# A two-tile mixer and six-block MLP on eight cores: a new front with circular sums, plain fp32 downs for the first tiles, and a third place for raw w1

## The chip, the cores and the metric

The kernel runs on the 8 cores of one Trainium2 chip, every core on its own rows of the input and with its own copy of the weights' stream. The time is that of the slowest core in microseconds (us) of device time, the median of 3 runs. A profile of one execution lists every instruction on the engines: PE (TensorE matmuls; PEld is its weight load), DVE (VectorE), ACT (ScalarE), POOL (GpSimd) and SP, which issues the transfers.

## What is computed

The reference, cut to what matters (b batch, h head, i and j the 8 rows of a head, l position):

```python
def xattn(k, v, q, ssm_kernel, D):         # k = v = ctx, q = layernorm(x)
    kv = einsum('bhil,bhjl->bijhl', k, v)
    y = causal_convolution(kv, ssm_kernel)  # written with an FFT, length L = 512
    out = y + kv * D
    return einsum('bijhl,bhil->bjhl', out, q)

x = x + tanh(g_xattn) * xattn(ctx, ctx, layernorm(x), ssm_kernel, D)
z = layernorm(x)
for i in range(6):
    z = gelu(z @ W1[i].T + B1[i]) @ W2[i].T + B2[i] + z   # 512 -> 2048 -> 512
    if i < 5: z = layernorm(z) * LN_G[i] + LN_B[i]
x = x + tanh(g_ffn) * z
```

All is float32. x and ctx are 8 x 256 x 512, so a core has 256 rows.

## The kernel before

A core holds its rows as two tiles of 128, A and B, and four heads (two in A, two in B).

**The front** makes the mixer. `turn_context` transposes ctx on PE, `spread_context` copies it to `cT`. The products of each row with its neighbours 0 to 4 further on round the circle of 8 (`near_pairs`, `far_pairs`: 4 x 64 + 32 = 288 columns) are convolved on PE with the matrix of taps `lags`, in `conv(T, h, lt)`. The taps come by four transfers, and `add_skip(h)` adds D on the diagonal, for which it waits for `lags` of that head and, for the first head, for the small transfer of `skip_sb`. Meanwhile `first_stats` (DVE) and `first_rstd` (POOL) give the first norm, ACT applies it, `turn_q` transposes it. A head's four positions are two pieces, which makes 8 units: `products(unit)` on DVE multiplies the convolved pairs in PSUM with q. As a pair (row, row + d) serves both its rows, each of the two positions of a unit takes three multiplications of 256, 192 and 64 columns; the rows of the second wrap past 8, so a line is 11 long and not 8. `add_up(unit)` sums the 8 terms, on POOL as three halving additions (704, 352, 176 columns), on DVE as one `tensor_reduce`; `fold` then adds the 3 columns that went past 8 back to the first ones, and a copy takes the rest over. `turn_out(T)`, `add_mix(T)` and `norm(0, T)` follow, and `turn(0, T)` gives the MLP its transposed input.

**The MLP** has, per block L, 16 tiles of the hidden width. The first K of them (7 in block 0, 3 later) go up with plain fp32 matmuls from raw w1, tile by tile and first for A, then for B (`who` is A or B; 4 matmuls of 128 columns each, L554). The others go up for both at once from split weights (hi and lo parts in fp32r, 12 matmuls of 256 columns, L566 to L568). Each down, for one tile and one of A and B, is three fp32r matmuls of 512 columns (L581 to L583) with hi and lo of h and of w2. ACT writes the hi part and the full value of the gelu (L689, L690), DVE or POOL subtracts (`hidden_lo`, L385); weights are split by ACT (`split_hi`, L674) and DVE, two early pieces by POOL (`split_lo`, L370). A profile record of PE is one pass; a plain fp32 matmul makes two.

**The order** on PE is written out by `steps(L)`. In block 0 it is seven ups of A, with downs four behind, then `turn(0, B)` (L532), seven ups of B, the nine for both, and the remaining downs; `turn(L + 1, A)` comes before the last two downs of B. The splits hang on the units by the tables FIRST_SPLITS and LATER_SPLITS.

**Transfers** all go through SP's queue in one order, 1 MB for four tiles of w1 or w2. Raw w1 and w2 have two places each, and a load waits until its place has been used (ups of B, or the split). `load_vectors(L)` brings gamma, beta and b2 (256 KB each). POOL's `residual(L, X)` makes z and its bias ready in `base`, in the last block with the gate and y1 as well; it first adds b2 to `vec_beta` (L803).

Some lines of the code before, of the transfers and of the first work of PE:

```python
for T in range(NT):
    sp.dma_start(ca[:, T, :], ctx_in[T]).then_inc(dma_c[T], 16)
    if T == 0:
        load_lags(0)
    sp.dma_start(y1[:, T, :], x[T]).then_inc(dma_x[T], 16)
    if T == 0:
        load_lags(1)
```

## Time and profile before

| what | value |
|---|---|
| median of 3 runs (lowest, highest) | 341.95 us (341.94, 342.2) |
| the profiled execution's own time | 341.98 us |
| its span on the slowest core (core 4) | 339.0 us |
| spans of the eight cores | 336.1 to 339.0 us |
| mean granted TensorE clock of core 4 | 0.973 |
| PE busy, share of the span | 94% |
| DVE, ACT, POOL | 70%, 57%, 31% |
| moved by DMA | 57.56 MB, mean 170 GB/s |

The span runs from the first to the last instruction of one core; what lies around it is 3.0 us. PE is busy nearly throughout, but the average hides stages: the first 60 us look otherwise than the rest. Times in the rows are from the span's start.

### The profile page before, as it was taken

Reading aid. Unit: us, or ns where it says so; the run is one execution under the profiler, and the core shown is the slowest. Engines: PE = TensorE matmul, PEld = TensorE weight load, DVE = VectorE, ACT = ScalarE, POOL = GpSimd, SP = SyncE. Lnnn points to the kernel's source line nnn. Section 1 sums busy time; section 2 is a strip of 40 time slices with the busy share of each in tenths; the row PEclk is TensorE's granted clock in tenths of the full one; section 3 lists DMA queues with packets and bytes.
Section 4 is the critical chain, followed back from the end, with each engine's and each line's share of the span. In section 5 each row is a group of like instructions: output and inputs, shape, how many; then the busy total and the mean of one; then the engine's idle time right before and its main releaser. Section 6 shows DMA issues by size and latency. Waiting matters only on the chain.

```text
span 339.0 us, 5455 instructions; the slowest of 8 cores (336.1 to 339.0 us)
## 1 busy us (share of the span) xinstructions
PE 317.0 (94%) x1984; PEld 278.6 (82%) x1984; DVE 237.4 (70%) x389; ACT 193.0 (57%) x380; POOL 104.8 (31%) x119
## 2 busy tenths in 40 slices
PE   5596867999999999999999999999999999998995
PEld 5374667989888899889999889998898998897984
DVE  3669997786467969369974579773599754799411
ACT  3056041687527959059884179781499750797420
POOL 3478473400019300048000084000390000794000
PEclk9599895999999999999999999999999999999999
DMA  7991003477951599703799205998137894065001
GB/s 146 308 261 70 1 0 124 132 228 263 262 204 29 208 276 309 260 7 126 249 296 338 80 10 207 257 326 241 49 126 245 270 313 135 0 219 155 2 0 62
DMA packets 11289, 57.56 MB, mean 170 GB/s; under 512 B 1792, under 2 KB 1792, under 8 KB 5120
## 3 DMA queue, kind: packets, MB, share of 16 engines
q1 hardware_dynamic: 11232, 57.22, 53.3%
q8 instruction: 16, 0.26, 0.3%
q0 software_dynamic: 32, 0.00, 0.3%
q14 instruction: 9, 0.07, 0.1%
HBM read 56.70 MB, written 0.52 MB: 169 GB/s over the span
## 4 chain that ended last, share of the span: by engine, by line
PE 81%; DVE 9%; DMA 4%; issue 2%; POOL 1%; ACT 1%; POOLq 0%; DVEq 0%
PE ps L581 13%; PE ps L583 12%; PE ps L582 12%; PE ps L554 10%; PE ps L566 10%; PE ps L567 9%; PE ps L568 9%; PE ps L508 3%; DMA skip_sb<-skip 3%; DVE summed L898 2%; DMA w_raw<-w 2%; PE ps L532 1%; DVE w_lo L370 1%; DVE prod L883 1%; DVE prod L886 1%
## 5 line engine op out<-in xcount | busy, mean ns | idle before, releaser
L566 PE MATMUL ps<-xT_hi,w_hi 128*128 128x256 f32 x296 | 82.6, 279 | 1.5 <-DVE w_lo L370 1.1
L567 PE MATMUL ps<-xT_lo,w_hi 128*128 128x256 f32 x296 | 82.0, 277 | 0.0
L568 PE MATMUL ps<-xT_hi,w_lo 128*128 128x256 f32 x296 | 82.0, 277 | 0.0
L689 ACT ACTIVATE h_hi<-ps,b 128x256 fp32r<-128x256 f32 (+1 forms) x118 | 51.8, 439 | 51.0 <-PE ps L568 28.4
L566 PEld LDWEIGHTS ps<-xT_hi,w_hi 128*128 128x128 f32 x296 | 55.6, 188 | 6.9 <-issue 3.9
L777 POOL TENSOR_SCALAR var_eps<-mv 128x1 f32<-128x1 f32 x12 | 3.5, 291 | 185.1 <-DVE mv L931 185.1
L370 DVE TENSOR_TENSOR w_lo<-w_raw,w_hi 128x1024 fp32r<-128x1024 f32 x40 | 55.2, 1381 | 6.7 <-ACT w_hi L674 6.0
L567 PEld LDWEIGHTS ps<-xT_lo,w_hi 128*128 128x128 f32 x296 | 55.7, 188 | 2.6
L568 PEld LDWEIGHTS ps<-xT_hi,w_lo 128*128 128x128 f32 x296 | 55.6, 188 | 0.0
L385 DVE TENSOR_TENSOR h_lo<-ps,h_hi 128x256 fp32r<-128x256 f32 (+1 forms) x101 | 37.9, 379 | 22.9 <-ACT ps L690 22.8
L554 PEld LDWEIGHTS ps<-xT_full,w_raw 128*128 128x128 f32 x352 | 43.3, 197 | 3.6 <-issue 1.7
L554 PE MATMUL ps<-xT_full,w_raw 128*128 128x128 f32 x352 | 44.4, 283 | 0.4 <-DVE prod L890 0.4
L674 ACT ACTIVATE w_hi<-w_raw 128x1024 fp32r<-128x1024 f32 x40 | 42.8, 1071 | 2.4 <-DMA w_raw<-w 2.4
L690 ACT ACTIVATE ps<-ps,b 128x256 f32<-128x256 f32 (+1 forms) x101 | 42.8, 423 | 0.0
L581 PE MATMUL ps<-w_hi_a,h_hi 128*128 128x512 f32 x96 | 40.5, 422 | 0.9 <-DVE h_lo L385 0.9
L581 PE MATMUL ps<-w_hi_b,h_hi 128*128 128x512 f32 x96 | 38.2, 398 | 0.0
L582 PE MATMUL ps<-w_lo_a,h_hi 128*128 128x512 f32 x96 | 38.2, 398 | 0.0
L583 PE MATMUL ps<-w_hi_a,h_lo 128*128 128x512 f32 x96 | 38.0, 396 | 0.0
L583 PE MATMUL ps<-w_hi_b,h_lo 128*128 128x512 f32 x96 | 37.8, 393 | 0.0
L582 PE MATMUL ps<-w_lo_b,h_hi 128*128 128x512 f32 x96 | 37.5, 391 | 0.0
L370 DVE TENSOR_TENSOR w_lo_b<-w_raw,w_hi_b 128x1024 fp32r<-128x1024 f32 x24 | 30.4, 1266 | 9.0 <-ACT w_hi_b L674 8.4
L370 DVE TENSOR_TENSOR w_lo_a<-w_raw,w_hi_a 128x1024 fp32r<-128x1024 f32 x22 | 31.4, 1429 | 4.1 <-ACT w_hi_a L674 3.7
(91 smaller groups left out, 463.7 us busy)
## 6 DMA issues: line engine op xcount, KB each, us to landing
w_raw<-w SPq DMA_DIRECT2D x48, 1024.0 KB, 7.7
vec_b<-bias SPq DMA_DIRECT2D x6, 256.0 KB, 11.6
vec_gamma<-gamma SPq DMA_DIRECT2D x5, 256.0 KB, 9.0
vec_beta<-beta SPq DMA_DIRECT2D x5, 256.0 KB, 9.6
lags<-taps SPq DMA_DIRECT2D x4, 256.0 KB, 8.4
ca<-ctx_in SPq DMA_DIRECT2D x2, 256.0 KB, 6.1
y<-x SPq DMA_DIRECT2D x2, 256.0 KB, 8.3
mixed_out<-base SPq DMA_DIRECT2D x2, 256.0 KB, 2.1
```

What stands on the lines that cost most here:

```text
L370: eng.tensor_tensor(flat(lo), flat(raw), flat(hi).bitcast(F32), ALU.subtract).then_inc(w_lo_ready[split_engine(item)], 1)
L385: eng.tensor_tensor(h_lo[:, t, c], full, h_hi[:, t, c].bitcast(F32), ALU.subtract).then_inc(h_ready[lo_engine(L, t, who)], 1)
L554: last = pe.matmul(ps[:, bank, 0:P], w1_raw[:, (t // 4) % 2, t % 4, c * P:(c + 1) * P], xT_full[:, c, cols(who)], start=(c == 0), stop=(c ...
L566: pe.matmul(acc_h, hi, xT_hi[:, c, :], start=(c == 0), stop=False)
L567: pe.matmul(acc_h, hi, xT_lo[:, c, :], start=False, stop=False)
L568: last = pe.matmul(acc_h, lo, xT_hi[:, c, :], start=False, stop=(c == LC - 1))
L581: pe.matmul(acc, h_hi[:, t, rows], hi, start=(t == 0), stop=False)
L582: pe.matmul(acc, h_hi[:, t, rows], lo, start=False, stop=False)
L583: pe.matmul(acc, h_lo[:, t, rows], hi, start=False, stop=(t == NH - 1)).then_inc(down_done, 1)
L674: act.activation(flat(hi), flat(raw), ACT.Copy).then_inc(w_hi_ready, 1)
L689: act.activation(h_hi[:, t, c], source, ACT.Gelu, bias=bias)
L690: act.activation(into, source, ACT.Gelu, bias=bias).then_inc(gelu_done, 1)
```

## The change

It does these things:

1. **Circular sums.** The products of the partner row are written where they belong in the circle of 8, for which each distance d takes two small multiplications (columns that do not wrap, and those that do), each for both positions of the unit. A unit takes 10 multiplications on DVE in place of 6. A line is 8 long, `add_up` has 512, 256 and 128 columns, `fold`, the copies and the clearing of `prod` are gone, and the last addition writes `mixT`. DVE too adds by halving. Units 0, 2, 4, 6 are summed by POOL, 1, 3, 5, 7 by DVE; the units' banks in PSUM are a table.
2. **Order of the front.** x of A comes ahead of the first lags, and ctx and x of B ahead of the second; `skip_sb` is issued by ACT. Of `first_rstd` POOL keeps the power, DVE does the rest. `turn_out(A)` comes after the first piece of B's second head.
3. **Fillers.** 9 fillers (128-column matmuls with the identity) instead of 5 ahead of the first transposes, 18 instead of 3 behind them, 8 ahead of `turn(0, A)` and 4 behind it.
4. **Plain downs.** A's first seven tiles of block 0 go down with one fp32 matmul of 512 columns from raw w2 and the full gelu: no hi or lo part, one gelu instead of two. Their order is new, B's downs in block 0 lag by four.
5. **Splits.** All lo parts are DVE's; three of the early ones move behind B's units.
6. **Third place for raw w1**, whose first load waits for y1 of B; loads in the order in which places come free, so the vectors come behind one more load of w1.
7. **POOL.** b2 is added to `vec_beta` between the two powers of a norm, and in the last block gate and y1 come behind both residuals. The chain of `norm` uses `tensor_scalar` in place of `scalar_tensor_tensor`.

```diff
+            order += [("up", t, A) for t in range(4)]
+            order += [("down", 0, A), ("up", 4, A), ("up", 5, A), ("down", 1, A), ("mix_out", 0, B), ("up", 6, A)]
+            order += [("down", t, A) for t in range(2, K - after_turn)]
...
-    SUMMED_BY = ("pool", "pool", "dve", "dve", "pool", "dve", "pool", "dve")
+    SUMMED_BY = ("pool", "dve", "pool", "dve", "pool", "dve", "pool", "dve")
+    Y_BANKS = (0, 2, 6, 0, 4, 2, 0, 4)
...
+    FIRST_SPLITS = {(B, 1): [("w1", 3)], (B, 4): [("w1", 4)], (B, 6): [("w2", 4)], (BOTH, 7): [("w1", 5)],
+                    (BOTH, 8): [("w2", 5)], (BOTH, 9): [("w1", 6)], (BOTH, 10): [("w2", 6)],
+                    (BOTH, 11): [("w1", 7), ("w2", 7)]}
+    EARLY_LO = {(B, 0): [("w2", 0, 1)], (B, 2): [("w2", 0, 2)], (B, 3): [("w2", 0, 3)]}
...
+            def down_plain(L, t, X):
+                pe.wait_ge(gelu_done, up_no[L, t, X])
+                pe.wait_ge(dma_w2[(t // 4) % 2], 16 * (2 * L + t // 8 + 1))
+                pe.matmul(ps[:, ACC_BANKS[X], :], h_full[:, full_slot[L, t, X], :], w2_raw[:, (t // 4) % 2, t % 4, :],
+                          start=(t == 0), stop=False).then_inc(down_done, 1)
...
+                for d in range(1, ND):
+                    for into, first, count in ((d, 0, R - d), (0, R - d, d)):
+                        last = dve.tensor_tensor(free_view(prod, at + (ND + d) * ROW + into,
+                                                           [[NB * R, 2], [R, NB], [1, count]]),
+                                                 bank_view(bank, d * NB * R + first, [[512, 2], [R, NB], [1, count]]),
+                                                 free_view(qT, q0 + first, [[q_step, 2], [WRAP, NB], [1, count]]),
+                                                 ALU.mult)
...
+            sp.dma_start(ca[:, A, :], ctx_in[A]).then_inc(dma_c[A], 16)
+            sp.dma_start(y1[:, A, :], x[A]).then_inc(dma_x[A], 16)
+            load_lags(0)
+            sp.dma_start(ca[:, B, :], ctx_in[B]).then_inc(dma_c[B], 16)
+            sp.dma_start(y1[:, B, :], x[B]).then_inc(dma_x[B], 16)
+            load_lags(1)
...
             for L in range(NL):
                 load_w2(L, 2)
-                if L == 0:
-                    load_w2(L, 3)
-                load_w1(L, 2)
                 load_w1(L, 3)
-                if L:
-                    load_w2(L, 3)
+                load_w2(L, 3)
                 if L < NL - 1:
+                    load_w1(L + 1, 0)
                     load_w2(L + 1, 0)
-                    load_w1(L + 1, 0)
                     load_w1(L + 1, 1)
                     load_w2(L + 1, 1)
+                    load_w1(L + 1, 2)
                     load_vectors(L + 1)
...
             keep_warm(5)
+            keep_warm(4)
             turn_context(A)
-            keep_warm(3)
+            keep_warm(18)
             conv(A, 0, 0)
-            conv(A, 0, 3)
-            turn_q(A)
+            conv(A, 0, 3, before_last=lambda: turn_q(A))
...
+            for L in range(1, NL):
+                variance_power(L, A)
+                pool.wait_ge(dma_vec, 16 + 48 * L)
+                link(pool.tensor_tensor(vec_beta, vec_beta, vec_b2[:], ALU.add))
+                variance_power(L, B)
```

The order of DVE in the front after the change, in words: stats of A, far pairs and first near pairs, `add_skip(0)`, two near pairs, rest of A's norm, last near pairs, stats of B, pairs of head 1, rest of B's norm, skips 1 and 2, products 0, skip 3, product 1, add 1, products 2 and 3, add 3, product 4, `add_mix(A)`, stats, product 5, rest of the norm, add 5, products 6 and 7, add 7, one split, `add_mix(B)`, norm of B.

## Rows read from the trace of the kernel before

**Rows 1.** Windows of core 4: us, busy (instructions), PEclk, DMA share, GB/s

```profile
12.40:42.70 30.30, 26.40 (x100) 19.37 (x100) 26.23 (x69) 10.70 (x21) 19.84 (x28) 0.87 0.47 143
42.70:62.00 19.30, 14.82 (x86) 13.34 (x87) 16.15 (x26) 5.93 (x17) 12.70 (x14) 0.82 0.20 59
62.00:97.70 35.70, 34.92 (x236) 31.55 (x235) 23.84 (x36) 22.65 (x45) 2.16 (x4) 1.00 0.80 256
97.70:335.60 237.90, 236.23 (x1547) 209.97 (x1545) 166.10 (x252) 150.14 (x292) 65.16 (x57) 1.00 0.53 170
```

**Rows 2.** Waits from 0 to 76 us: total, times, longest

```profile
PE ps L520 <- DVE mixT L906: 6.6, 2, 4.4
...
DVE prod L883 <- ACT qT L632: 2.5, 1, 2.5
```

**Rows 3.** Timeline of the start, core 4: start, duration, engine, line

```profile
1.69 2.50 PE L588 MATMUL ps<-ident 128*128 128x128 f32 x10 [1.69 <-POOL ident L817]
1.93 0.76 POOL L821 DMA_DIRECT2D skip_sb<-skip  x1
...
8.08 0.69 DVE L858 BATCH_NORM_STATS2 st<-y 128x6 f32<-128x512 f32 x1 [4.28 <-DMA y<-x]
...
11.41 0.35 DVE L868 SCALAR_TENSOR_TENSOR lags<-anti,skip_sb,lags 128x128 f32<-128x128 f32 x1 [2.42 <-DMA skip_sb<-skip]
...
12.45 4.78 PE L508 MATMUL ps<-pairs,lags 128*128 128x288 f32 x10 [6.12 <-DVE pairs L351]
13.22 0.69 DVE L858 BATCH_NORM_STATS2 st<-y 128x6 f32<-128x512 f32 x1
...
18.66 0.43 DVE L883 TENSOR_TENSOR prod<-ps,qT 128x256 f32<-128x256 f32 x1 [2.49 <-ACT qT L632]
```

**Rows 4.** Window in which the clock rises: us, PEclk, DMA share, GB/s

```profile
16.50:17.00 0.50, 0.78 1.01 292
```

**Rows 5.** Timeline of core 7, the first skip added

```profile
9.24 0.35 DVE L868 SCALAR_TENSOR_TENSOR lags<-anti,skip_sb,lags 128x128 f32<-128x128 f32 x1
```

**Rows 6.** Timeline of DVE, half a unit of products and the next's start

```profile
33.53 0.41 DVE L883 TENSOR_TENSOR prod<-ps,qT 128x256 f32<-128x256 f32 x1
33.86 0.34 DVE L886 TENSOR_TENSOR prod<-ps,qT 128x192 f32<-128x192 f32 x1
34.13 0.21 DVE L890 TENSOR_TENSOR prod<-ps,qT 128x64 f32<-128x64 f32 x1
34.26 0.41 DVE L883 TENSOR_TENSOR prod<-ps,qT 128x256 f32<-128x256 f32 x1
```

**Rows 7.** Timeline, POOL and DVE both reading SBUF

```profile
46.87 2.36 POOL L370 TENSOR_TENSOR w_lo_a<-w_raw,w_hi_a 128x1024 fp32r<-128x1024 f32 x1
46.90 2.40 DVE L909 COPY mixT<-summed 128x80 f32<-128x80 f32 x1
```

**Rows 8.** Timeline, A's first normed rows and matmuls of each kind

```profile
23.29 5.02 PE L508 MATMUL ps<-pairs,lags 128*128 128x288 f32 x20
...
40.33 0.86 DVE L940 TENSOR_SCALAR xn<-y,mv,ln 128x512 f32<-128x512 f32 x1
...
59.44 0.40 PE L581 MATMUL ps<-w_hi_a,h_hi 128*128 128x512 f32 x1
59.67 0.39 PE L582 MATMUL ps<-w_lo_a,h_hi 128*128 128x512 f32 x1
...
61.97 3.73 PE L554 MATMUL ps<-xT_full,w_raw 128*128 128x128 f32 x32
```

**Rows 9.** Later blocks: landing and issue of a vector, B's norm, a stall

```profile
vec_b<-bias SPq DMA_DIRECT2D x6, 256.0 KB, 11.6
...
271.26 0.67 SPq L421 DMA_DIRECT2D vec_b<-bias  x1
...
290.25 0.16 DVE L937 SCALAR_TENSOR_TENSOR ln<-mv,ln 128x1 f32<-128x1 f32 x1 [0.80 <-POOL ln L778]
...
306.42 0.47 PE L581 MATMUL ps<-w_hi_a,h_hi 128*128 128x512 f32 x1 [0.93 <-DVE h_lo L385]
```

More of the change, by code:

```diff
@@ L155, in mixer_mlp_kernel, with plain_down @@
     w1_items = [s for s in hi_no if s[0] == "w1"]
+    for item in EARLY_SPLITS[:1] + [s for L in range(NL) for t, who in units(L) for s in lo_behind(L, t, who)]:
+        lo_no[item] = len(lo_no) + 1
+    def plain_down(L, t, X):
+        return L == 0 and X == A and t < plain(0)
     def lo_engine(L, t, who):
[L159 removed]
+        return "pool" if who == A and t > 0 else "dve"
     h_no, h_count = {}, {"pool": 0, "dve": 0}
```

329 lines of the change are left out of this document (157 added, 172 removed).

## The prediction, made before the changed kernel was run

> **What bounds the kernel now.** I read the windows of the slowest core first, cut where the first ups of A and of B and the turn of block 1 lie. From 97.7 us on PE is busy for 236.2 of 237.9 us, and in the third stretch for 34.9 of 35.7 [rows 1]: there PE is the bound, and an edit pays only by what it takes out of PE's queue or out of a stall. The first 62 us are different. PE is busy for 26.4 of 30.3 and 14.8 of 19.3 us, and its mean granted clock is 0.87 and 0.82 [rows 1]: idle, and slow after having been idle. Then the waits: PE stands 6.6 us for `mixT`, which DVE folds [rows 2]. Last the timeline, which shows the chain itself: the skip transfer issued at 1.93, the first skip added at 11.41, the first convolution at 12.45, q, the first product at 18.66, and then DVE without a gap up to A's normed rows, 41.2 (40.33 + 0.86) [rows 3, 8]. So the time is the front's chain up to B's first up at 61.97 [rows 8], plus a PE-bound rest of 277.0 us to the span's end. That chain runs through DVE, with PE only from 42.7.
>
> **The start (edits 2 and 3).** The first convolution needs lags of head 0 and the skip. The third 256 KB transfer had landed by 8.0, when stats of A began [rows 3]; in the new order the lags are third, so 8.0 for them. The skip on POOL's queue was used at 11.41 on core 4, but by 9.24 on core 7 [rows 3, 5], so it isn't bound to the bytes ahead of it. Issued by ACT at about 2.3, it lands between 3 and 11.8 (the same 9.4 from issue to use); I take up to 8.0. PE then gives the later date. Ten filler passes took 2.50, so nine fillers are 4.2 to 4.5 us from 1.69 [rows 3]. That is the rate of the 1.2 GHz level though the row says 1.00: ten passes of the convolution took 4.78 from 12.45, twenty took 5.02 later, and the clock rose at about 16.6, PE having worked since 12.45 [rows 3, 4, 8]. With work from 1.69 on I take it as up by about 6, an estimate from that one rise. Transposes to 6.6, 18 fillers at 0.22 give 10.6; cold they would be 8 us, 14.6. So the first convolution comes at 10.6 instead of 12.45, and at full clock.
>
> DVE, however, decides when products start. x of B lands one place earlier, by a 256 KB transfer at some 300 GB/s, 0.9: 12.3 instead of at most 13.2. From there to the first product DVE had 18.66 - 2.5 (its wait for q) - 13.2 = 3.0 us of work [rows 2, 3]. One skip less (-0.3), the four small operations of B's norm (+0.8, at the 0.16 to 0.21 of the nearest short rows [rows 6, 9]) and 0.5 for sharing with POOL's pairs: 4.0. First product at 16.3, which is 2.4 earlier. q is ready by then: convolution from 10.6, four of its matmuls at 0.5, then turn and copy, 1.5.
>
> **DVE's chain to A's normed rows (edit 1).** A position took 0.73 for 256, 192 and 64 columns, start to start 0.33, 0.27, 0.13 [rows 6]; that is 65 ns and 1.04 ns per column. A unit now is 2 x (0.33 + 0.13) = 0.92 and six small ones of 112, 16, 96, 32, 80 and 48 columns, by that line 0.79: 1.71 in all. If each costs the 0.21 of the 64-column row, 1.28, it is 2.2. I take 1.8. A sum on DVE is 512, 256 and 128 columns, by the same slope from the row of 256 at 0.41 (0.68, 0.41, 0.28) 1.4 with hand-offs. While POOL works, a DVE operation on SBUF can stand: the copy of 80 columns took 2.40, just as long as POOL's subtraction beside it [rows 7]. POOL's operations here are at most 1.2 (its 704-column addition cut to 512 columns), so each of DVE's sums pays 0 to 2.5; I take 1.0. From the first product to A's normed rows: six units 10.8, two sums 2 x 2.45 = 4.9, a skip 0.3, `add_mix` with stats 1.7 (0.68 by the slope, 0.69 [rows 3], two short ones), the rest of the norm 1.6 (three short ones, 0.6 for 512 columns, 0.4 for POOL beside them): 19.3, ending at 35.6. The folds and copies cost nothing any more. Before it was 41.2.
>
> Here the trace carries a rule of the Trainium skill (GPSIMD Engine Reference, Specifications): POOL's way into SBUF is shared with VectorE, with contention when a DVE instruction has two SBUF inputs. By that rule the change is dubious, since it replaces a reduction with one input by additions with two; the 2.40 us copy agrees that waits of a whole POOL operation occur.
>
> **A's ups and plain downs (edit 4).** Turn and copy bring A's first up to 36.8 instead of 42.7. An up is 8 passes of the 32 in 3.58 to 3.73, 0.9 us [rows 8]. The plain down of 512 columns isn't in the trace; by the convolution, 288 columns in 0.50, it is 0.89, by the ups, 128 in 0.225, 0.90; the old one is 3 x 0.23 = 0.69 [rows 8]. So PE pays 0.2 x 7 = 1.4 us, and in return nothing waits for lo parts: seven second gelus and POOL's seven subtractions go, all hidden work. PE from A's first up: 7 x 0.9 + 6 x 0.89 + two turns 0.9 + one more down 0.9 = 13.4, ending at 50.2 as B's first up. DVE's chain for B runs beside it: from 35.6, a sum 1.45, two units 3.6, a sum 2.45, a split 1.2 make 44.3; PE reaches `turn_out(B)` after six ups and two downs at 44.0. Then mix and stats 1.7, POOL's power 0.9 (DVE stood 0.80 for it in a later norm [rows 9]), norm 1.2: 48.1, and PE comes to the turn at 48.9. Both chains agree within 0.8, so neither alone can be shortened further. B's first up: 50.2 against 61.97, **11.8 earlier**. PE is idle there for about 1 us at most, so I expect its clock to stay up.
>
> **The rest of block 0 (edits 5 and 6).** PE's work is the same 35 us. Three early splits move to DVE behind B's ups: its work for B's first five tiles is, by the slope, 5 x 0.28 for the subtractions of 128 columns, 0.68 for 512, and 5 x 1.2 for splits of 1024: 8.1, started near 51 plus what POOL holds it up, against need at about 60.7, when PE has done six more ups and four downs and comes to tile 8. The cover is 0.5 to 1 us. w1's third load is issued when y1 of B is there, 45, and needed at 60; w2's third at 54.4, landing at 60 to 62. I put stalls equal to the 0.8 us that this stretch has now [rows 1]. If the cover is gone it costs as much as it is short, up to 1.5.
>
> **Later blocks (edits 6 and 7).** In block 5 PE stalls 0.9 while POOL's residuals slow DVE [rows 9]; with one POOL addition gone from there, -0.8. The addition of b2 now runs beside the chain of A's norm, which was alone. `tensor_scalar` under POOL took 0.86 for 512 columns in one row, where the slope above gives 0.6 [rows 6, 8]: from 0 to 0.3, or 1.28 if it is held for the whole addition. PE waits for the turn, so this counts five times: +1.0 taken (0 to 6.4).
>
> **Sum.** 339.0 - 11.8 - 0.8 + 1.0 + 0.4 for new hand-offs (four of 0.1) = 327.8; with the 3.0 around the span **330.8 us**. The profiled execution (341.98) stands 0.03 over the median of 341.95, so that is also the forecast for the median.
>
> **Rivals.**
>
> *The skip lands no earlier* (chance 0.20). 9.4 us after an issue at 2.3 is 11.7. DVE stands at `add_skip(0)`, and behind it are all pairs, A's and B's norm and so the products: 12.1 plus its work of 6.3 is 18.4 instead of 16.3. For it speaks core 4's row, against it core 7's [rows 3, 5]. Time 332.9. The Trainium skill (DMA: Bandwidth & Descriptors, Issuing engines are not separate DMA queues) says that another issuing engine saves only issue time, and would have the skip land so; the 2 us between cores show that bytes ahead aren't all.
>
> *DVE becomes longer* (0.18): small products at 0.21 and whole POOL operations in front of each of its sums. 8 x 0.4 + 3 x 0.6 = 5.0 more: 335.8. It decides from 0.8 us, as the two chains leave no more slack. Against it: the 64-column row starts its follower after 0.13 [rows 6].
>
> *The ends are kinder* (0.10): units at 1.71, sums free of POOL, no cost at the norms. DVE gains about 3 but PE, from 36.8, only what comes before it, so 2 us: 328.5.
>
> *Slower than before: the vectors come late* (0.04). POOL now stands at their transfer between the two powers of a norm, with B's power behind it, then B's turn and all of PE. Issued at 271.26, landing 11.6 later at 282.9, behind one more megabyte (3.2 at 320 GB/s) 286.1, and 1.28 for the addition: 287.4. B's power was ready at 290.2 [rows 9], so POOL began it 0.9 earlier, at 289.3, and 1.9 us are left. Each us beyond costs 1 in each of five blocks. To lose 11 us they must land 4.1 later. Price at 4.5 late: 343.8.
>
> *The change does nothing* (0.02): PE starts earlier but waits for w1 and w2 from then on, 342. Speaks against it that the DMA queues are at 0.20 from 42.7 to 62 [rows 1].
>
> **Chances and range.** The forecast, 330.8 with its own range 329.2 to 332.2, has 0.46. A difference under 0.2% (0.7 us) is about what a measurement of this kernel can't tell from none. Faster 0.94 (forecast and three rivals), same 0.02, slower 0.04. The range reaches over the kind end and the longer DVE: 328.0 to 336.5.
>
> **What would show it.** First convolution at 10.6 with the clock at 1.00 from 6 on; first product at 16.3; a unit of products of 1.8; A's normed rows at 35.6; A's first up at 36.8, B's at 50.2, the turn of block 1 at 86; plain down passes 0.45 apart; POOL never waiting for a vector. Wrong it would be by a skip after 9, a clock at 0.50 after 12, `add_up` rows on DVE over 1 us each, or a gap over 1 us in front of the third w2 split.

## The result and the profile after

The changed kernel takes 337.79 us (median of four runs, 337.68 to 339.92) where the kernel before, run beside it, takes 342.07: a ratio of 0.9882, 95% interval 0.9846 to 0.9917. It is faster, by 4.3 us or 1.2% and not by the 11.1 us forecast, and lies 1.3 us above the range. The profiled execution took 337.87 us with a span of 336.1; its slowest core is core 2, the other spans are 331.4 to 335.9.

The same windows as in [rows 1], for core 2 of the changed kernel: us, busy time (instructions) of PE, PEld, DVE, ACT and POOL, PEclk, DMA share, GB/s.

```profile
12.40:42.70 30.30, 29.44 (x170) 24.56 (x169) 27.23 (x108) 12.36 (x23) 16.67 (x25) 1.00 0.46 139
42.70:62.00 19.30, 19.30 (x123) 15.24 (x122) 11.76 (x23) 9.24 (x23) 3.65 (x4) 1.00 0.47 145
62.00:97.70 35.70, 32.61 (x190) 27.71 (x189) 22.67 (x39) 18.98 (x39) 5.55 (x9) 0.95 0.72 240
97.70:335.60 237.90, 231.09 (x1499) 203.75 (x1497) 164.90 (x240) 147.14 (x281) 50.47 (x51) 1.00 0.49 166
```

The first two stretches are what was wanted: PE busy, clock 1.00 for 0.87 and 0.82. But in the third PE is now idle for 3.1 us instead of 0.8 and slower for a while, and in the last for 6.8 instead of 1.7. The rows of the start, which answer to [rows 3, 8] (start, duration, engine, line):

```profile
8.24 0.34 DVE L902 SCALAR_TENSOR_TENSOR lags<-anti,skip_sb,lags 128x128 f32<-128x128 f32 x1
10.82 2.11 PE L526 MATMUL ps<-pairs,lags 128*128 128x288 f32 x8
14.30 0.42 DVE L918 TENSOR_TENSOR prod<-ps,qT 128x256 f32<-128x256 f32 x1 [0.31 <-ACT qT L663]
33.81 0.91 DVE L970 TENSOR_SCALAR xn<-y,mv,ln 128x512 f32<-128x512 f32 x1
36.31 3.81 PE L572 MATMUL ps<-xT_full,w_raw 128*128 128x128 f32 x32
44.79 3.60 PE L593 MATMUL ps<-w_raw,h_full 128*128 128x512 f32 x8
49.80 4.37 PE L572 MATMUL ps<-xT_full,w_raw 128*128 128x128 f32 x37
```

B's first up is at 49.80: 12.2 us earlier than before. After that, A's statistics at the turn of block 1 and of block 5 date the rest. First the kernel before (core 4), then the changed one (core 2):

```profile
94.36 0.69 DVE L930 BATCH_NORM_STATS2 st<-base 128x6 f32<-128x512 f32 x1
282.40 0.69 DVE L930 BATCH_NORM_STATS2 st<-base 128x6 f32<-128x512 f32 x1
```

```profile
86.39 0.69 DVE L960 BATCH_NORM_STATS2 st<-base 128x6 f32<-128x512 f32 x1
278.96 0.69 DVE L960 BATCH_NORM_STATS2 st<-base 128x6 f32<-128x512 f32 x1
```

Of 12.2 us only 8.0 are left at 86.39: **block 0 loses 4.2**. Four blocks take 192.57 us instead of 188.04, and from 278.96 to the end it is 57.1 instead of 56.6: **the later blocks lose 5.1**. 12.2 - 4.2 - 5.1 is the 2.9 by which the span is shorter (339.0 to 336.1). The rest of this text is mostly about those two losses.

**Block 0.** ACT splits w2(1,0) into hi and lo for the next block ahead of the gelus of the last tiles. Its load is issued at 66.39 and it has landed 8.4 us later. ACT and DVE wait, the gelu and its lo part stand behind them, and PE waits 2.81 for `h_lo`. On core 3 of the same execution the load goes out at 64.11, is used at 71.68, and PE waits 1.12. The timelines of SP, ACT and PE on core 2, then on core 3 (waits in brackets):

```profile
66.39 0.33 SPq L431 DMA_DIRECT2D w_raw<-w  x1
74.76 1.06 ACT L708 ACTIVATE w_hi_a<-w_raw 128x1024 fp32r<-128x1024 f32 x1 [2.80 <-DMA w_raw<-w]
77.56 0.47 PE L609 MATMUL ps<-w_hi_b,h_hi 128*128 128x512 f32 x1 [2.81 <-DVE h_lo L402]
```

```profile
64.11 0.33 SPq L431 DMA_DIRECT2D w_raw<-w  x1
71.68 1.06 ACT L708 ACTIVATE w_hi_a<-w_raw 128x1024 fp32r<-128x1024 f32 x1 [1.77 <-DMA w_raw<-w]
74.48 0.47 PE L609 MATMUL ps<-w_hi_b,h_hi 128*128 128x512 f32 x1 [1.12 <-DVE h_lo L402]
```

The windows that follow, of core 2 and then of core 4, where PE waited 2.58 at the same place:

```profile
74.00:78.00 4.00, 1.19 (x9) 0.98 (x8) 2.04 (x3) 3.24 (x6) 0.00 (x0) 1.00 1.00 352
78.00:82.00 4.00, 4.00 (x19) 3.61 (x18) 3.01 (x5) 2.68 (x6) 0.00 (x0) 0.59 1.03 309
```

```profile
78.00:82.00 4.00, 4.00 (x25) 3.52 (x24) 3.18 (x5) 2.82 (x6) 0.00 (x0) 1.00 1.03 344
```

After its idle 2.8 of 4 us core 2's clock falls to 0.59 for the next 4 us, most of the way to the lower level of 1.2 GHz. That costs another 1.6 us. But cores 4 and 0, after waits of 2.58 and 2.60, stay at 1.00, and core 4's span is only 0.2 shorter (335.9): the fall of the clock is part of core 2's account, but the time would be nearly the same without it. A's first statistics of block 1 stand at 81.75, 82.36 and 82.51 on cores 3, 5 and 1, whose longest wait is 1.1 to 1.2 us, and at 84.44 to 86.39 on the five cores that wait 2.3 to 2.8. The forecast amounts to 94.36 - 11.8 = 82.6. So up to here it holds on three cores and fails on five, and the time is that of the slowest. For core 2 the loss is 2.3 of more idle time plus 1.7 of clock (1.64 and 0.08 in two windows), 4.0 of 4.2.

**The later blocks.** Around the turn of block 2, DVE and POOL. Before:

```profile
143.36 0.16 DVE L937 SCALAR_TENSOR_TENSOR ln<-mv,ln 128x1 f32<-128x1 f32 x1 [0.99 <-POOL ln L778]
...
143.99 0.55 DVE L940 TENSOR_SCALAR xn<-base,mv,ln 128x512 f32<-128x512 f32 x1
...
149.94 0.55 DVE L940 TENSOR_SCALAR xn<-base,mv,ln 128x512 f32<-128x512 f32 x1
...
154.78 1.79 DVE L370 TENSOR_TENSOR w_lo<-w_raw,w_hi 128x1024 fp32r<-128x1024 f32 x1 [0.23 <-ACT w_hi L674]
```

After:

```profile
136.39 1.29 POOL L866 TENSOR_TENSOR vec_both<-vec_both,vec_b 128x512 f32<-128x512 f32 x1
136.45 0.27 DVE L967 TENSOR_SCALAR ln<-ln,var_eps 128x1 f32<-128x1 f32 x1 [0.99 <-POOL ln L808]
137.20 0.76 DVE L970 TENSOR_SCALAR xn<-base,mv,ln 128x512 f32<-128x512 f32 x1
143.53 0.68 DVE L970 TENSOR_SCALAR xn<-base,mv,ln 128x512 f32<-128x512 f32 x1
145.60 1.64 DVE L982 TENSOR_TENSOR xT_lo<-xT_full,xT_hi 128x512 fp32r<-128x512 f32 x1
147.63 1.30 DVE L982 TENSOR_TENSOR xT_lo<-xT_full,xT_hi 128x512 fp32r<-128x512 f32 x1
148.46 1.63 POOL L831 TENSOR_TENSOR base<-base,vec_both 128x512 f32<-128x512 f32 x1
148.85 2.31 DVE L387 TENSOR_TENSOR w_lo<-w_raw,w_hi 128x1024 fp32r<-128x1024 f32 x1
151.32 0.36 PE L584 MATMUL ps<-xT_hi,w_hi 128*128 128x256 f32 x1 [0.58 <-DVE w_lo L387]
```

From the end of the wait for POOL's power to the end of A's normed rows it is 1.51 us instead of 1.18, for B 1.43 instead of 1.20, and PE now waits 0.58 for the third split of w1. Together 1.14; the block period, the mean of four blocks, grew from 47.01 to 48.14, by 1.13. The third split can be read as an arrest: POOL's addition ends at 150.09, and the split ends 1.07 later, which is about its undisturbed 1.21. DVE seems to work only once POOL's operation is over.

One loss isn't on core 2. POOL's addition of b2 stands for its transfer at the turn of block 1 on the seven other cores, 0.2 to 4.6 us, and on some at a later turn too. Where it then starts together with A's normed rows, these are held until it is nearly over, and PE waits for them: on core 4 0.87 us there and 0.50 at a later turn. DVE and POOL of core 4:

```profile
87.59 1.59 DVE L970 TENSOR_SCALAR xn<-base,mv,ln 128x512 f32<-128x512 f32 x1
87.62 1.28 POOL L866 TENSOR_TENSOR vec_both<-vec_both,vec_b 128x512 f32<-128x512 f32 x1 [0.82 <-DMA vec_b<-bias]
```

### The profile page after: what moved, and what is told of

Read it like the earlier page. It is cut to its first block, busy times and chain, and to the rows that moved or that the text cites. A ratio compares the mean times of both kernels' runs of the same rounds, so it can differ in the third digit from the quotient of the medians.

```text
span 336.1 us, 5570 instructions; the slowest of 8 cores (331.4 to 336.1 us)
## 1 busy us (share of the span) xinstructions
PE 323.2 (96%) x2039; PEld 281.7 (84%) x2039; DVE 232.0 (69%) x425; ACT 191.3 (57%) x369; POOL 79.2 (24%) x100
## 4 chain that ended last, share of the span: by engine, by line
PE 75%; DVE 15%; DMA 5%; ACT 2%; issue 1%; POOL 1%; POOLq 0%; SPq 0%
PE ps L609 10%; PE ps L611 10%; PE ps L610 10%; PE ps L584 8%; PE ps L572 8%; PE ps L585 8%; PE ps L586 8%; PE ps L526 5%; DMA w_raw<-w 5%; DVE w_lo L387 4%; PE ps L616 3%; PE ps L550 2%; DVE xT_lo L982 2%; PE ps L593 2%; DVE w_lo_a L387 2%
## 5 line engine op out<-in xcount | busy, mean ns | idle before, releaser
L728 ACT ACTIVATE h_hi<-ps,b 128x256 fp32r<-128x256 f32 (+1 forms) x111 | 49.0, 442 | 47.8 <-PE ps L586 36.0
L807 POOL TENSOR_SCALAR var_eps<-mv 128x1 f32<-128x1 f32 x12 | 2.6, 217 | 203.1 <-DVE mv L961 203.1
L387 DVE TENSOR_TENSOR w_lo<-w_raw,w_hi 128x1024 fp32r<-128x1024 f32 x26 | 35.6, 1371 | 3.5 <-ACT w_hi L708 2.8
L609 PE MATMUL ps<-w_hi_a,h_hi 128*128 128x512 f32 x89 | 37.2, 418 | 0.3 <-DVE h_lo L402 0.3
L387 DVE TENSOR_TENSOR w_lo_a<-w_raw,w_hi_a 128x1024 fp32r<-128x1024 f32 x24 | 29.8, 1240 | 8.1 <-ACT w_hi_a L708 8.0
L610 PE MATMUL ps<-w_lo_a,h_hi 128*128 128x512 f32 x89 | 35.2, 395 | 0.0
L611 PE MATMUL ps<-w_hi_a,h_lo 128*128 128x512 f32 x89 | 35.0, 394 | 0.0
L741 ACT ACTIVATE xT_full<-ps,b_cols,g_cols 128x128 f32<-128x128 f32 x20 | 8.1, 453 | 47.0 <-PE ps L550 47.0
L572 PEld LDWEIGHTS ps<-xT_full,w_raw 128*128 128x128 f32 x256 | 30.1, 192 | 2.9 <-issue 2.3
L572 PE MATMUL ps<-xT_full,w_raw 128*128 128x128 f32 x256 | 31.1, 277 | 0.0
```

The lines of the kernel that those rows point to most:

```text
L387: eng.tensor_tensor(flat(lo), flat(raw), flat(hi).bitcast(F32), ALU.subtract).then_inc(w_lo_ready, 1)
L572: last = pe.matmul(ps[:, bank, 0:P], w1_places[w1_place(L, t // 4)][:, t % 4, c * P:(c + 1) * P], xT_full[:, c, cols(who)], start=(c == 0) ...
L609: pe.matmul(acc, h_hi[:, t, rows], hi, start=(t == 0), stop=False)
L610: pe.matmul(acc, h_hi[:, t, rows], lo, start=False, stop=False)
L611: pe.matmul(acc, h_lo[:, t, rows], hi, start=False, stop=(t == NH - 1)).then_inc(down_done, 1)
L728: act.activation(h_hi[:, t, c], source, ACT.Gelu, bias=bias)
```

## The experiments

Eighteen runs on five more chips, numbered 1 to 5 here. These chips granted less clock than that of the first comparison (0.88 to 0.95 on the mean instead of 0.97 to 1.00), in most of them less on one half of the chip than on the other. So a kernel is compared only with the changed kernel without an edit (the unedited kernel below) on its own chip, where that ran (not on chip 1), and on each half by itself: the median of a half's four spans, then the median over the runs. The half with the higher clock is named first; on chips 1 and 3 that is not the same half for every kernel. Medians of a half scatter by 1 to 2 us from run to run, so a difference under about 1 us is not told from none.

```
chip  kernel                    median us   better half (clock)   other half
1     before                    360.42      353.6 (0.903)         356.3
      late splits               349.10      344.7 (0.940)         346.1
      chain as before           357.56      352.9 (0.925)         354.5
      sum as before             348.15      342.9 (0.946)         344.8
      all three                 349.33      344.4 (0.941)         346.5
2     before                    361.53      352.9 (0.911)         357.6
      changed, again            356.10      343.5 (0.950)         353.5
      w2 first                  356.93      344.6 (0.942)         354.0
      w2 first, sum as before   356.48      342.5 (0.945)         354.0
      few fillers               359.10      344.8 (0.940)         355.2
3     before                    361.32      356.9 (0.889)         356.8
      changed, again            354.55      343.8 (0.949)         351.7
      late residuals            359.59      353.9 (0.912)         356.8
      and chain                 359.62      353.6 (0.913)         357.1
      and w2 first              361.09      354.1 (0.909)         358.7
4     before                    362.96      349.2 (0.925)         358.9
      changed, again            358.24      344.1 (0.946)         355.5
      sum as before             357.51      342.1 (0.948)         355.2
      late splits               358.28      343.3 (0.950)         356.2
      skip on POOL              358.76      343.2 (0.950)         356.1
5     before                    360.15      351.4 (0.913)         356.9
      changed, again            352.45      345.5 (0.942)         349.5
      late splits, sum as before 351.60     343.0 (0.942)         347.5
```

On chip 1 the ratios to the kernel before are 0.9687 (0.9640 to 0.9734) for the late splits, 0.9932 (0.9901 to 0.9963) for the chain, 0.9661 (0.9592 to 0.9731) for the sum, 0.9695 (0.9645 to 0.9746) for all three. On chip 3 they are 0.9954 (0.9935 to 0.9973) for the late residuals, 0.9949 (0.9928 to 0.9970) with the chain, 1.0001 (0.9969 to 1.0033) with w2 first. The others have no interval.

**The changed kernel again, beside other kernels (chips 2 to 5).** No edit.

> The changed kernel once more, nothing edited, as the yardstick for the runs beside it: the three runs before that kept its front stood at 0.966 to 0.970 of the kernel before at a granted clock of about 0.94, while its own first ratio was 0.988 at a clock of 0.99 to 1.00. If the ratio depends on the clock that the chip grants (less is granted to the kernel before, 0.90), it stands near 0.970 wherever the clock is 0.94 and near 0.988 wherever it is 0.99. If it does not depend on it, it is 0.988 again, and then the late splits and the late sum on GpSimd of the three runs are worth some 1.8% each, far more than the 2.8 us and the 0.2 to 0.3 us a norm that their waits show.

> The changed kernel once more, nothing edited, as the yardstick of this chip: 0.988 of the kernel before where the clock stays near 1.00, 0.97 where TensorE is granted 0.90 to 0.95 (the last chip showed 343.4 us against 353.1 on the die that was not disturbed). The cores that wait over 2 us for the GELU behind the split of w2(1,0) should again be those whose first statistics of block 1 stand after 84.

> The changed kernel once more, nothing edited, as the yardstick of this chip: 0.988 of the kernel before at a clock near 1.00, 0.970 to 0.975 at 0.90 to 0.95.

> The changed kernel, nothing edited, as the yardstick: 0.988 of the kernel before at a clock near 1.00; 343 to 344 us on the cores of a die whose clock is 0.95, 353 to 356 on a die at 0.90.

On the better halves of chips 2 to 5 it is 5 to 13 us faster than the kernel before; that one is granted 0.89 to 0.93 there and this one 0.94 to 0.95. The ratios there are 0.963 to 0.985, those of the whole times, which follow the worse half, 0.979 to 0.987. So the ratio differs from chip to chip with the clocks granted, as the first theory had it, if not as simply: a ratio of 0.966 to 0.970 on chip 1 is no proof of an edit there. PE's wait behind the split of w2(1,0) is shorter here, where PE is slower: 0.3 to 1.9 us on some cores, none on the others.

**Later splits in block 0 (chips 1 and 4).**

```
+    FIRST_NEXT_SPLITS = {(BOTH, 13): [("w2", 0)], (BOTH, 14): [("w2", 1)], (BOTH, 15): [("w1", 1)]}
-        ahead = NEXT_SPLITS.get((who, t), []) if L < NL - 1 else []
+        ahead = (NEXT_SPLITS if L else FIRST_NEXT_SPLITS).get((who, t), []) if L < NL - 1 else []
```

> Changed kernel with the three splits of block 1's weights moved, in block 0 alone, from behind units 11, 12 and 13 to behind 13, 14 and 15. Theory T (the 12.2 us won at B's first up are partly lost because ACT waits 2.8 us for the transfer of w2 of block 1, PE then waits 2.8 us for h_lo and its clock falls): the wait of PE at the first down of 0.5 us or more between 74 and 78 us goes, the clock stays at 1.00, and the time falls by 3 to 5 us, to 333 to 335 us. Rival R (the transfers are the bound as a whole, so that the wait only moves to the next place): time within 1 us of 337.8 us.

> The three splits that block 0 makes for block 1 one place of two tiles further back each, so that the GELU of the last pairs of block 0 doesn't stand behind a tile that has not landed. Theory: the wait of 1.1 to 2.8 us at the down products of block 0 goes, 1 to 3 us faster than the changed kernel if the clock is near 1.00; if it is 0.90 to 0.95, the wait in the slowest cores is 1.2 to 1.9 and it gives 1 at most. Rival: the splits then stand beside the norm and the turn of block 1 and the first units of block 1 wait for them: no gain or 1 us slower.

The wait is gone. On chip 4 ACT no longer stands for w2(1,0) on any core, where in the changed kernel beside it it stood 0.5 to 2.3 us on seven, and PE waits for no `h_lo` in block 0, where it waited 0.70 and 0.33 on cores 5 and 6; on chip 1 no core waits there either. A's statistics of block 1 come 1.0 and 1.7 us earlier on those two. In the time it doesn't show: 0.8 us less on the better half, 0.7 more on the other, both within the scatter. On core 6 POOL's addition then stands 5.46 us for b2, and PE waits 1.03 for POOL's `h_lo` and 0.91 for B's normed rows, so what block 0 gave is lost at the next turn. The mechanism holds; what it gives at a clock of 1.00, where the wait is 2.8, no run shows.

**w2 ahead of w1 (chip 2).**

```
-                    load_w1(L + 1, 0)
                     load_w2(L + 1, 0)
+                    load_w1(L + 1, 0)
```

> The first w2 tile of the next block is loaded ahead of its first w1 tile, nothing else. Theory: block 0 loses its time because w2(1,0), issued at 66.4 behind w1(1,0), lands after ScalarE wants to split it at 72, and ScalarE and VectorE have the last GELUs of block 0 behind that split. Ahead of w1(1,0) it is issued at 58.1 and lands 8 us earlier; the wait of 2.8 us is gone and with it the fall of the clock behind it: 2.8 to 4.5 us faster than the changed kernel at a clock near 1.00, in block 0 alone, and in the later blocks nothing, as their loads are early. Rival, that the queue is full and an earlier tile only makes another late: w1(1,0), then issued at 66.4, is wanted by the plain units at the turn at 86 and lands by 75, so the rival needs a wait in block 1 of the same size, and gives 0. On a chip that holds the clock at 0.81 through block 0 the wait is not there in the first place, and both expect 0.

The wait in block 0 is gone, as the theory has it: from 60 to 90 us PE of the four cores of the better half is busy for all 30.0 us (28.8 to 30.0 in the changed kernel beside it). But it is granted 0.84 to 0.86 there for 0.91, and from 90 us on 0.95 in both, so nothing is gained: the better half is 1.1 us slower (the other 0.5, within the scatter). On this chip the clock took back what the wait gave; why it is lower isn't settled.

**The chain of the norm as before (chip 1), and all three edits of chip 1.**

```
-                link(dve.tensor_scalar(tmp, power, var_eps[:], power, ALU.mult, ALU.mult))
-                link(dve.tensor_scalar(tmp2, tmp, -0.5, 1.5, ALU.mult, ALU.add))
-                link(dve.tensor_scalar(rstd, tmp2, power, None, ALU.mult))
+                link(dve.scalar_tensor_tensor(out=tmp, in0=var, scalar=EPS, in1=power, op0=ALU.add, op1=ALU.mult))
+                link(dve.tensor_scalar(tmp2, tmp, power, -0.5, ALU.mult, ALU.mult))
+                link(dve.scalar_tensor_tensor(out=rstd, in0=tmp2, scalar=1.5, in1=power, op0=ALU.add, op1=ALU.mult))
```

> Changed kernel with the three small operations of the norm's chain back as scalar_tensor_tensor, tensor_scalar, scalar_tensor_tensor. Theory N (the chain of tensor_scalar and the slower write of xn behind it cost 0.3 us in each of ten norms, on the path of PE): the xn row falls from 0.68 to 0.76 us back to 0.55 us, the time falls by 2 to 3 us, to about 335.3 us. Rival (xn is slow for another reason, its place in memory or POOL beside it): the xn row stays at 0.7 us and only 0.1 us per norm comes back, 336.8 us.

> The three edits together (late splits in block 0, chain back, addition back). If the three theories hold and add up: 7 to 11 us under the changed kernel, 327 to 331 us. If they share their slack (a wait removed uncovers the next): 331 to 334 us.

The chain alone is the slowest edit on chip 1. Its core 4 at the turn of block 2, and its waits (total, times, longest):

```profile
142.73 1.29 POOL L866 TENSOR_TENSOR vec_both<-vec_both,vec_b 128x512 f32<-128x512 f32 x1
142.80 1.24 DVE L967 SCALAR_TENSOR_TENSOR ln<-mv,ln 128x1 f32<-128x1 f32 x1 [0.99 <-POOL ln L808]
```

```profile
PE ps L550 <- DVE xn L970: 12.2, 12, 1.4
```

An operation on 128 x 1, which took 0.16 in the kernel before, stands for the whole of POOL's sum: 142.80 + 1.24 is 144.04, 142.73 + 1.29 is 144.02. PE now waits for the norms, 12 times on this core and less often on cores 0 to 3. The `tensor_scalar` in its place took 0.27 beside the same POOL operation. The Trainium skill (GPSIMD Engine Reference, Specifications) names contention with POOL for VectorE instructions with two SBUF inputs or in a 2-port perf mode. The 1.24 is a case of two inputs, and agrees. But one tensor from SBUF is no protection: the normed rows of core 4 above took 1.59 with one, and so did the copy of [rows 7], 2.40.

With all three edits the sum is elsewhere, the rows are 0.16, 0.21, 0.16 and 0.55 again, and A's statistics are 6.0 from B's; but PE still waits 3.1 to 3.3 us for the third splits, and the kernel is no faster than with the sum alone. DVE of core 0 with all three edits, at the turn of block 2:

```profile
149.82 0.29 DVE L404 TENSOR_TENSOR h_lo<-ps,h_hi 128x128 fp32r<-128x128 f32 x1 [1.14 <-ACT ps L731]
150.03 1.69 DVE L984 TENSOR_TENSOR xT_lo<-xT_full,xT_hi 128x512 fp32r<-128x512 f32 x1
151.65 2.31 DVE L389 TENSOR_TENSOR w_lo<-w_raw,w_hi 128x1024 fp32r<-128x1024 f32 x1
```

POOL's rows from B's power up to the first operation of the residuals are those of the kernel before again (0.48, 0.74, 1.28 and 1.68 for 0.47, 0.74, 1.28 and 1.68). What is left is an edit in DVE's own queue that the list of changes doesn't name: `rows_lo(L, B)`, the lo part of B's turned rows, now comes behind the `h_lo` of B's first tile and not ahead of it. In the kernel before it began 0.17 after the end of A's (at 152.85, for 1.50), and the split behind it took 1.79; here DVE first stands 1.14 for that tile's gelu, and B's lo part and the third split slide further under POOL's residuals. No run puts that order back, so this is read from the rows and not shown.

**The sum of beta and bias behind the norms (chips 1 and 4; on chip 2 with w2 first).**

```
                 variance_power(L, A)
-                pool.wait_ge(dma_vec, 16 + 48 * L)
-                link(pool.tensor_tensor(vec_beta, vec_beta, vec_b2[:], ALU.add))
                 variance_power(L, B)
                 for t in range(1, plain(L)):
                     hidden_lo(pool, L, t, A)
+                pool.wait_ge(dma_vec, 16 + 48 * L)
+                link(pool.tensor_tensor(vec_beta, vec_beta, vec_b2[:], ALU.add))
                 residual(L, A)
```

> Changed kernel with the addition of b2 to beta back behind B's power and the h_lo parts, ahead of the residuals. Theory P (the early addition lets POOL's residuals begin 1.3 us earlier, beside DVE's densest work, so that the third w1 split comes late and PE waits 0.6 us in each of five blocks): those waits shrink to under 0.2 us, the time falls by 2 to 3.5 us, to about 335 us. Rival: no change within 0.5 us, because POOL's work only moves against DVE's.

> The sum of beta and the down bias back behind the norms, as in the kernel before, nothing else. Theory: 0.2 us for each A norm of blocks 1 to 5, from A's statistics to B's 6.06 for 6.27, so 1.0 us below the changed kernel in all, 0.3%; in the pair of kernels with the other order of loads it was 342.4 for 344.5 us, which is twice that. Rival, that GpSimd's residuals, later by the sum's 1.3 to 1.5 us, take it back in the next splits: w2's first split took 2.10 for 1.21 there; then it is equal within 0.5 us.

> The same order of loads, and the sum of beta and the down bias on GpSimd back behind the norms, ahead of the residuals. Theory: the early sum holds the port that VectorE and GpSimd share beside A's norm: xn back from 0.76 to 0.55 in A, 6.06 instead of 6.27 from A's statistics to B's, 0.2 us in each of five blocks, 1.0 us together beyond the order of loads alone; the kernel then stands 3.5 to 5.5 us below the changed one at a clock near 1.00. Rival, that the residuals, which begin 0.9 us later, come beside B's norm and the third split of w1 instead and take it back: equal to the order of loads alone.

Core 7 of chip 4:

```profile
139.58 0.55 DVE L970 TENSOR_SCALAR xn<-base,mv,ln 128x512 f32<-128x512 f32 x1
...
151.03 2.31 DVE L387 TENSOR_TENSOR w_lo<-w_raw,w_hi 128x1024 fp32r<-128x1024 f32 x1
```

A's normed rows take 0.55 for 0.77 in the unedited kernel beside it, and from A's statistics to B's it is 6.06 or 6.07 for 6.28. The better half gains 2.0 us at the same clock (342.1 for 344.1), 2.1 with w2 first, the other half 0.3 and nothing. The step is shown: the early sum costs 0.2 us a norm of A. That makes 1.0 of the 2.0. With the sum later POOL no longer stands for b2 on any core, and PE's waits of 0.94 and 0.90 for A's normed rows, one each on cores 4 and 6 of the unedited kernel, are gone too; the rest isn't accounted for. The third split still takes 2.31, and PE's waits for it stay (3.3 to 3.4 us on the better half), so the sum is not what delays it: the theory of the first run failed in that.

**The residuals behind the third split (chip 3).** To the edit before it adds one line ahead of the sum; then the chain as before, then w2 first as well.

```
+                pool.wait_ge(w_lo_ready, lo_no["w1", L, 2])
```

> In blocks 1 to 5 GpSimd makes its sum of beta and the down bias and both residuals only after VectorE has made the low half of the third w1 tile; the rest is the changed kernel. Theory: VectorE's wide operations stand still until GpSimd's current one ends, so that the low halves of the rows take 1.64 and 1.30 instead of 0.68 and the third split 2.31 instead of 1.21 us, and TensorE waits 0.6 for that split in every block. With GpSimd silent there, the split ends 2 us earlier, the six waits of 0.6 (3.3 us in all) are gone, and A's norm has back the 0.2 that the early sum took: 0.8 us a block, 4 us in all below the changed kernel. Rival: the split waits for ScalarE's high half or for its place in the queue, not for GpSimd: then the waits of 0.6 stay and only the 0.2 a norm comes back, 1 us in all. Second rival: the residuals now stand beside the next splits and GELU halves of VectorE and make those late instead: a new wait of TensorE at the plain units' end, and no gain.

> The late residuals of the run before and the three short operations of the norm in the form of the kernel before. Theory: the operations take 0.16, 0.21 and 0.16 again for 0.27, 0.15 and 0.21, and B's scaling then begins beside the other GpSimd operation and takes 0.55 for 0.68 to 0.75: from A's statistics to B's 5.95 to 6.00 us for 6.27, and B's norm 0.2 to 0.25 shorter too: a further 0.3 to 0.5 us a block, 1.5 to 2.5 us in all below the late residuals alone. Rival: as when the chain alone was changed back (six to seven us for 6.27 between the statistics), the new phase meets a GpSimd operation and loses more than it gains; with the sum moved away there is no wide operation left that it could meet, so this would need another one, the low halves of the GELU (0.46 to 0.74).

> The same, and the first w2 tile of the next block loaded ahead of its first w1 tile. Theory: where the clock is near 1.00, the wait of 2.3 to 2.8 us in block 0 is gone on the cores that have it, 2 to 4 us below the run without it. Where the clock is 0.90 to 0.95 the wait is 1.5 at most and the order of loads gave nothing (344.5 for 343.4 us with a clock of 0.942 for 0.950): equal to the run without it, within 1 us. If block 0's loss came from the rate of the DMA queue as a whole and not from the order, it gives nothing on either.

The timeline of core 6, of DVE in block 2 and of PE in block 1, and its window after the first of the two waits:

```profile
150.68 0.68 DVE L983 TENSOR_TENSOR xT_lo<-xT_full,xT_hi 128x512 fp32r<-128x512 f32 x1
152.70 0.68 DVE L983 TENSOR_TENSOR xT_lo<-xT_full,xT_hi 128x512 fp32r<-128x512 f32 x1
153.47 1.23 DVE L387 TENSOR_TENSOR w_lo<-w_raw,w_hi 128x1024 fp32r<-128x1024 f32 x1
...
110.63 0.52 PE L609 MATMUL ps<-w_hi_a,h_hi 128*128 128x512 f32 x1 [0.71 <-DVE h_lo L402]
112.52 0.39 PE L584 MATMUL ps<-xT_hi,w_hi 128*128 128x256 f32 x1 [0.84 <-DVE w_lo L387]
```

```profile
112.00:116.00 4.00, 3.48 (x15) 3.32 (x16) 4.00 (x6) 1.15 (x4) 0.00 (x0) 0.57 0.72 268
```

Here the arrest is shown. With POOL silent the three operations take 0.68, 0.68 and 1.23 for 1.64, 1.30 and 2.31, and the wait of 0.6 is gone. But POOL's five operations now lie beside the next splits, which take 2.28, 1.78, 1.97, 2.30 and 1.97; PE waits 0.71 and 0.84 a little later, in every block, and around these waits its clock is 0.57 for 4 us, where the unedited kernel's core has 0.87. The second rival won: 5 us slower as a whole, 2 and 13 us on the two halves (both kernels' same halves compared). The waits from 90 us on sum to 6.0 to 7.8 us a core, where the changed kernel beside it has 3.2 to 4.8; that is enough for the 2 us. The 13 go with a mean clock of 0.906 for 0.949, which the waits don't explain, as the other half has them too. The chain gave nothing more, and w2 first made it 0.5 to 1.6 us slower.

**Few fillers (chip 2).** The fillers are 5 and 3, and none around A's first turn.

> The fillers on TensorE are cut to those of the kernel before (five at the start, three between the turns and the conv, none around the first turn of the context), everything else stays. Theory: the fillers hold the clock up, so that the conv runs at 1.00 from its start; with three of them for 18, TensorE idles between 7 and 10.8 and around 34 to 36. If the clock then falls as it did in the kernel before (0.50 for the first 8 us of its conv), the conv's first product comes up to 4 us later and all of it reaches the end: 2 to 5 us slower. Rival: without fillers the conv starts as early, its work is wanted by VectorE at 14.3 and hides a slow clock: within 1 us, and less than nothing if the fillers' power is what brings the later fall to 0.81 on chips that grant less.

Core 7 in windows from the last products to A's ups, and its row of A's ups; then one of the windows and the same row of the changed kernel beside it:

```profile
30.00:34.00 4.00, 1.89 (x9) 1.14 (x7) 3.86 (x17) 0.00 (x0) 3.26 (x5) 0.81 0.00 0
34.00:38.00 4.00, 3.13 (x16) 2.83 (x15) 3.93 (x18) 1.15 (x3) 0.92 (x1) 0.52 0.00 0
38.00:42.00 4.00, 4.00 (x23) 3.90 (x22) 3.66 (x10) 1.16 (x4) 1.87 (x3) 0.62 0.00 0
```

```profile
35.36 6.51 PE L572 MATMUL ps<-xT_full,w_raw 128*128 128x128 f32 x32 [0.86 <-ACT xT_full L733]
```

```profile
34.00:38.00 4.00, 3.90 (x32) 3.58 (x31) 3.83 (x12) 0.60 (x1) 1.98 (x3) 0.95 0.00 0
```

```profile
37.39 3.81 PE L572 MATMUL ps<-xT_full,w_raw 128*128 128x128 f32 x32
```

The fillers ahead of the convolution are not what pays: with three of them it begins at 7.92 instead of 9.97 and still at full clock, and the first product comes at 13.50 instead of 14.18. Those around A's turn are: without them PE is idle for half of 30 to 34, the clock falls to 0.52 and 0.62, and the same 32 passes of A's ups take 6.51 instead of 3.81 us. As a whole 3.0 us slower, on the halves 1.3 and 1.7.

**The skip issued by POOL (chip 4).** The same transfer, taken from ACT and put behind POOL's masks.

> The 64 byte skip row is issued by GpSimd behind its masks, as in the kernel before, nothing else. Theory: issued at 1.9 instead of 0.86 and in GpSimd's slower way (11.41 on the slowest core and 9.24 on another before, 8.24 now), it is added 1 to 3 us later, and as the conv waits for it, the conv begins 1 to 3 us later; the first product comes at 14.3, and all of it reaches the end: 1 to 3 us slower. Rival: the conv's slices and the pairs keep VectorE until 10.8 anyway and the skip hides: within 0.5 us.

Issued at 1.93 it is added at 7.56 on core 6 and 9.28 on core 4, where PE's convolution begins at 9.68 and 9.83; issued by ACT, 8.23 and 8.85, convolution at 10.94 and 9.72. On the halves it is 0.9 faster and 0.6 slower, both within the scatter: no difference is shown, and on these cores the convolution doesn't begin later when the skip comes later, so the skip isn't its limit.

**Late splits and the sum as before (chip 5).**

> The splits for block 1 two tiles' places later in block 0, and the sum of beta and bias back behind the norms. Apart they gave 0.8 and 2.0 us at a clock of 0.95 (343.3 and 342.1 for 344.1 us). Theory: they lie in different blocks and add up, 2.5 to 3 us faster there, and 3 to 5 us at a clock near 1.00, where the wait in block 0 is longer. Rival: the end is set by the clock's fall as much as by the waits, and what a wait gives back is taken by a longer fall: then 1 to 2 us at 0.95 and a lower mean clock.

It is 2.5 and 2.0 us faster than the changed kernel on the two halves at the same clock; the 2.5 is clear of the scatter, the 2.0 isn't. The sum alone gave 2.0, so that the parts add up isn't shown. The medians of the slowest core, 351.60 and 352.45, are 0.8 apart with ranges that overlap (348.87 to 354.18, 351.71 to 353.47). It is the best version seen beside the changed kernel; that it is faster as a whole is not shown beyond its scatter.

## Why the prediction was wrong

**Right in size: the front, with two misses that cancel.** The convolution begins at 10.82 (10.6 forecast) with the clock up, A's normed rows end at 34.7 (35.6), A's first up is at 36.31 (36.8), B's at 49.80 (50.2). The first product comes at 14.30, not 16.3: the 12.3 for x of B and the 4.0 behind it were too cautious, its statistics stand at 10.37. A unit takes 1.73 (1.8), a sum on DVE 2.1 and 2.0 and not 2.45. But from the first product to A's normed rows it is 20.4 us and not 19.3, as DVE stands 1.76 for `turn_out(A)`: PE works on the convolution without a gap from 23.78 and comes to that turn at 29.11, when the sums have been ready since 26.2. The prediction had DVE run through without a wait; that the date came out within 0.9 is partly luck. A plain down is 0.89 or 0.90 per matmul (3.60 for eight passes), as worked out. Of the rivals, the skip that lands no earlier fell (added at 8.24), and so did the longer DVE.

**Wrong as a sign, small in price: "POOL never waiting for a vector".** It waits on seven of eight cores at the turn of block 1. The rival of the late vectors had this mechanism and took its margin, 1.9 us, from block 5 alone; at the end of block 0 the DMA queue is full. It cost PE 1.4 us on core 4 and 0 on core 2.

**Wrong: "the rest of block 0, stalls equal to the 0.8 that this stretch has now".** That section looked at the splits and loads inside block 0 and missed those which block 0 does for block 1. The load of w2(1,0), which the changed order puts behind a megabyte of w1(1,0), is ready 8 us after its issue; with PE 12 us ahead of its old time ACT comes to its split first, and ACT's queue holds the gelu of the last tiles behind it. The price on core 2 is 3.1 us of idle time instead of 0.8, plus 1.7 of clock; on cores 0 and 4 it is the idle time alone. The rival "PE starts earlier but waits for w1 and w2" had this mechanism, but took back all or nothing: it was argued away from the idle DMA queue between 42.7 and 62, and the load that mattered was issued at 66.39; from 62 to 86 the DMA share is 0.99 to 1.03.

**Mis-sized: the later blocks, +1.0 - 0.8 forecast, +5.1 measured.** The sum of b2 was costed at its own place, with 0.2 per norm, and that term is right (0.2 per norm of A on two chips). The stall of 0.9 in block 5 shrank to 0.35, so the -0.8 was 0.6. Three were left out: B's normed rows, 0.13, which now lie beside POOL's halves of the gelu; the new form of the chain, 0.27, 0.15 and 0.21 for 0.16, 0.21 and 0.16, that is 0.1 in each norm of A and B; and the 0.6 by which PE waits for the third split of w1, some 3 us in five blocks and the largest. That this split is slow because POOL's residuals lie beside it is shown, as it takes 1.23 with POOL silent. What moved them together isn't the sum of b2, nor the sum and the chain together: with both as before the split takes 2.31 all the same. The rows point to DVE's own queue, where B's lo part now stands behind a gelu, and no run tests that. That POOL arrests DVE was in the prediction, from [rows 7], for the front. It wasn't carried to the turn of each later block.

**The sum.** Forecast span 327.8, measured 336.1, 8.3 more: 4.2 in block 0, 4.9 in the later blocks, less 0.4 from a front that was earlier and 0.4 for hand-offs that didn't show.

**Open.** What the late splits give at a clock of 1.00; whether the third split is fast again with B's lo part in its old place; why the order with w2 first lowers the clock; and why the late residuals cost one half of the chip 2 us and the other 13.

## What to carry to other kernels

When a change brings an engine ahead by 12 us, list everything that the queues beside it do for the next stage in that time, with issue, landing and first use, and compare each with the new date, not only the loads that the edit names. When work of POOL is taken from one place, its neighbours in the queue move too: write down the new pairs of POOL and two-input DVE operations, each of which can stand for a whole operation of the other. The same holds when two operations of DVE change places. And look at the single cores: three of eight were on the forecast at the turn of block 1, and the time is that of the worst.

## What the runs showed of the hardware

A wait of PE can cost its clock as well, but need not: it was granted 0.59 for the 4 us after a wait of 2.81, 0.57 around two of 0.71 and 0.84, and 0.52 and 0.62 after two idle us at A's turn, but 1.00 after waits of 2.60 and 2.58 on two other cores of the first of these executions. The low means lie near the lower level of 1.2 GHz.

On chips 1 to 5 the clock also fell with no wait ahead of it. Core 6 of the changed kernel on chip 5, one window of many alike:

```profile
116.00:120.00 4.00, 4.00 (x25) 3.71 (x24) 2.36 (x3) 2.62 (x6) 0.00 (x0) 0.81 0.98 301
```

PE is busy throughout and is granted 0.81, neither of the two levels; all eight cores show 0.81 in this window and the next. The Trainium skill (TensorE: Matmul & The Clock Gate, Seeing it yourself) tells of a limiter of the peak current which takes a whole die to 13/16 of the clock when three or more of its cores run dense matmuls. 13/16 is 0.81, so these rows agree. The first comparison's chip, with all eight cores as dense, showed 0.99 to 1.00 and so didn't do it. The kernel before was granted less on chips 2 to 5 (0.89 to 0.93 on the better halves) than the changed one (0.94 to 0.95), though it is idle more; its profile comes from the first chip, so these runs don't say where.
